# Second attention pass: TensorE adds the gathered rows of every chunk, in place of TensorE and VectorE in turn

### What is the reference?

```python
proj_s = feature @ W_s.T
proj_t = feature @ W_t.T
z = proj_s[src] + proj_t[dst]
z = jnp.where(z >= 0, z, NEG_SLOPE * z)
e = (z @ W_attn.T)[:, 0]
m = jax.ops.segment_max(e, src, num_segments=n)
e_exp = jnp.exp(e - m[src])
denom = jax.ops.segment_sum(e_exp, src, num_segments=n)
alpha = e_exp / denom[src]
msg = feature[src] * alpha[:, None]
agg = jax.ops.segment_sum(msg, dst, num_segments=n)
return agg @ W_fc.T + b_fc
```

### What does the change do?

In the second pass the last argument of `expand` is always true, so TensorE closes every chunk's sum with the identity product over the gathered rows. `add_rows` on VectorE is not called any more, and `take_score` reads every chunk's sum from PSUM.

```diff
                     if valid(it, r + 1):
-                        expand(pe, hbuf, tile_of(pe, dst_tile_i, it, r + 1), it, r + 1, uses2, CHUNKS, WSRC, r % 2 == 0)
+                        expand(pe, hbuf, tile_of(pe, dst_tile_i, it, r + 1), it, r + 1, uses2, CHUNKS, WSRC, True)
...
-                    if valid(it, r) and r % 2 == 0:
-                        add_rows(dve, WSRC, it, r, CHUNKS)
                     if valid(it, r - 1):
-                        take_score(dve, WSRC, it, r - 1, CHUNKS, r % 2 == 0, r // 2 + 1)
+                        take_score(dve, WSRC, it, r - 1, CHUNKS, True, 0)
```

### What does the profiler show before the change?

One profiled execution on the slowest core, in us unless ns is written; L12 is line 12 of the kernel. 1 busy time (PEld: TensorE's weight loads), 2 busy tenths in 40 slices (PEclk: granted clock), 3 DMA queues, 4 the chain that ended last, 5 costly groups with the idle time before them and its releaser, 6 DMA issues. The chain is left out here.

```text
span 5000.9 us, 95009 instructions
## 1 busy us (share of the span) xinstructions
PE 4271.1 (85%) x14285; PEld 2476.0 (50%) x14286; DVE 3294.6 (66%) x9212; ACT 1575.8 (32%) x5824; POOL 3120.6 (62%) x3147
## 2 busy tenths in 40 slices
PE   2999899948999988888978988789788999799996
PEld 1666555525555422222553334333347777576765
DVE  5676888867888657775345555566535666477775
ACT  5533222222222200000220001000026777566664
POOL 2884677736777447774037775677727777366664
PEclk9999999979999999999975566555679999899998
DMA  2100333333333357774023334333324333366665
GB/s 79 28 2 8 94 99 99 99 65 98 99 95 95 80 154 209 209 210 122 0 72 105 105 105 91 98 105 105 105 59 124 102 103 104 77 184 186 184 186 147
DMA packets 212830, 536.40 MB, mean 107 GB/s; under 512 B 57349, under 2 KB 88287, under 8 KB 212758
## 3 DMA queue, kind: packets, MB, share of 16 engines
q0 software_dynamic: 173600, 492.91, 36.4%
q1 hardware_dynamic: 35338, 41.28, 2.6%
q10 hardware_dynamic: 3820, 1.43, 0.1%
HBM read 501.79 MB, written 33.38 MB: 107 GB/s over the span
## 5 line engine op out<-in xcount | busy, mean ns | idle before, releaser
L891 POOL DMA_INDIRECT G<-table,stage x2080 | 2012.4, 968 | 1204.4 <-issue 662.7
L954 PE MATMUL bank<-G,sel 128*125 128x256 f32 (+2 forms) x4160 | 1847.2, 539 | 270.4 <-DMA G<-table,stage 155.2
L954 PEld LDWEIGHTS bank<-G,sel 128*125 128x125 f32 x4160 | 826.9, 228 | 1371.6 <-issue 495.6
L988 DVE TENSOR_TENSOR acc<-bank,acc 125x257 f32 (+2 forms) x1248 | 641.0, 514 | 459.4 <-PE bank L954 323.1
L1208 PE MATMUL bank<-G,acc 125*128 125x416 f32 x1600 | 719.1, 531 | 154.6 <-ACT acc L1244 83.2
L891 POOL DMA_INDIRECT G<-table_src,stage x416 | 402.4, 967 | 261.6 <-DVE stage L871 161.2
L863 ACT ACTIVATE stage<-src_idx 128x4 int32 (+1 forms) x416 | 82.6, 201 | 1505.8 <-PE bank L954 1466.8
L1244 ACT ACTIVATE acc<-acc,G 125x128 f32<-125x128 f32 x800 | 281.7, 392 | 782.9 <-DVE acc L1218 774.1
L891 POOL DMA_INDIRECT G<-table_pt,stage x416 | 406.4, 977 | 129.3 <-issue 127.1
L1208 PEld LDWEIGHTS bank<-G,acc 125*128 125x128 f32 x1600 | 270.0, 189 | 299.8 <-issue 179.1
L1519 DVE SCALAR_TENSOR_TENSOR G<-bank,wa_b 128x258 f32<-128x258 f32 x624 | 264.0, 423 | 206.6 <-PE bank L1503 198.4
(11 more groups left out here) (276 smaller groups left out, 5666.5 us busy)
## 6 DMA issues: line engine op xcount, KB each, us to landing
G<-table,stage POOLq DMA_INDIRECT x2080
G<-table_pt,stage POOLq DMA_INDIRECT x416
G<-table_src,stage POOLq DMA_INDIRECT x416
table<-acc SPq DMA_DIRECT2D x25, 250.0 KB
table<-acc SPq DMA_DIRECT2D x50, 125.0 KB
records_s<-acc POOLq DMA_INDIRECT x225, 2.7
table_pt<-hbuf SPq DMA_DIRECT2D x25, 126.0 KB
table_src<-acc SPq DMA_DIRECT2D x1, 3149.4 KB
```

The lines of the kernel that those rows point to most:

```text
L891: pool.indirect_dma_start(gathered(width, r), None, table, bass.IndirectOffsetOnAxis(ap=stage[:, r:r + 1], axis=0))\
L954: nc.tensor.matmul(bank[r % NPS][0:P, 0:width], sel[:, r % NSEL, :], gathered(width, r), start=True, stop=True).then_inc(summed, 1)
L988: nc.vector.tensor_tensor(row, summed_in, row, ALU.add).then_inc(added, 1)
```

### How long did it take before?

| | |
|---|---|
| median of 3 runs | 5005.49 us (5005.48 to 5007.48) |
| profiled execution, own time | 5002.66 us |
| its span | 5000.9 us |
| TensorE matmul busy (PE) | 4271.1 us, 85% |
| VectorE busy (DVE) | 3294.6 us, 66% |
| GpSimd busy (POOL) | 3120.6 us, 62% |
| ScalarE busy (ACT) | 1575.8 us, 32% |
| second attention pass | about 4370 to 4970 us of the span |

### What was expected?

The prediction took TensorE to bound the second pass: 416 chunks at no less than 1.41 us give 587 us, remaining waits make it about 1.45 us a chunk, 603 us, 11 us more than today; 5016 us forecast, range 5000 to 5034.

### What happened to the run time?

Change in run time: +0.32%.

With TensorE adding the gathered rows of every chunk the kernel takes 5021.48 us (median of 8 runs, 5016.61 to 5023.22), against 5005.48 us before (8 runs, 5002.19 to 5008.19). The ratio is 1.0032, with a 95% interval of 1.0021 to 1.0042: 16 us slower. The profiled execution's span is 5017.7 us, against 5000.9 us.

What follows compares the result with a forecast made beforehand.

Steps and rivals of the forecast that it cites:

- Afterwards TensorE bounds the pass, and no step is under 1.41 us: Second attention pass: with the identity pair in every chunk, each TensorE step takes at least 1.41 us, against 0.97 us without it.
- TensorE already set the pace before: Second attention pass before the change: TensorE sets the pace, busy 279.92 of 300 us, 1.42 us a chunk.
- The gain and the loss nearly cancel: Second pass: 416 chunks take 587 us without waits against 592 us today; with waits 603 us, 11 us more.
- The way to the other side: Second pass: nearly all waits vanish, including the last per group of four chunks; 5000 us, marginally below today's.
- The remaining waits come from the loop's boundaries and refills: Second pass after the change: 0.03 to 0.06 us of waits per chunk stay, from loop boundaries and refills behind them.
- The old waits come from the chain over VectorE: TensorE before the change: 0.23 us of waits and refills a chunk; waits come from a VectorE chain, and most go.
- VectorE's freed time buys nothing: VectorE in the second pass: losing 208 additions (86.9 us of durations) gains nothing, since it isn't the limit.

### Why was the prediction right on the time and wrong on two of its reasons?

**The main cause.** The change gives TensorE 208 more pairs of identity products of 0.44 us, 91 us of streaming, in a pass in which it was already the busiest engine (279.92 of 300 us), and most of that fits into time in which it had waited. TensorE's part of the change alone, with VectorE's addition kept, cost 36.5 us (5041.4 against 5004.9 us); the other 55 us, worked out and not measured by themselves, took the place of waits. VectorE's part alone, with the addition left out of the scores, gave 20.8 us back (4984.1 us). 36.5 - 20.8 = 15.7 us, and the whole change measured 16.0 us: the two parts add up, and the first is larger.

**Afterwards TensorE bounds the pass, and no step is under 1.41 us: right.** This came from reading the advance in the chain of waits (0.44 + 0.44 + 0.11 + 0.43), not the durations of single matmuls, which overlap. With the tile lookup taken out of the changed kernel TensorE was busy for 300.00 of 300 us at 1.414 us a chunk.

**TensorE already set the pace before: only in part.** From 4400 to 4900 us its products were 59.4% of the chain that ended last before the change, against 99.9% after it. A chunk took 1.41 us where TensorE's work was 1.19 us; the other 0.22 us were waits behind VectorE, ScalarE and the lookup, and the refills after them.

**The gain and the loss nearly cancel: right, with the size a little low.** I forecast 603 us for the pass, with 0.03 to 0.06 us of remaining waits per chunk, and 11 us more in all. The pass takes 601.6 us, 601.6 / 415 = 1.450 us a chunk, 0.036 us above the floor, and grew by 14.9 us. What was off is today's pass: I took 592 us for it, from the 1.42 us a chunk of one stretch, and it is 586.7 us. That the waits lie in the range is luck in part, since no row gave it and its cause was another. 5016 us were forecast, 5021.5 us measured. The way to the other side that I had named, nearly no waits and 5000 us, is what the changed kernel does without the lookup: 5004.8 us.

**The remaining waits come from the loop's boundaries and refills: wrong.** They come from the lookup of the tile number on TensorE: the expansion (`expand`) multiplies with the own rows of a tile whose number is loaded at run time, once per chunk, a sequence of 0.52 us in TensorE's sequencer. The weight load that needs it never begins less than 0.84 us after the load of the number. Without the lookup the changed kernel took 5004.8 us, 17 us less, and TensorE was never idle from 4600 to 4900 us, not even at the loop's boundaries, which come every 16 chunks. The refills are real (0.70 us for a pair behind a wait, not 0.44), but they follow the lookup's waits. I had seen "issue" in the chain of waits and passed over it. That label means only that no other engine is to blame; the line of the sequencer's own operations (L910) says what it was doing. The Trainium skill, "Runtime: NRT & Kernel Launch", section Instruction fetch mechanics, gives about 200 ns per register for the register loads that the runtime puts around a kernel, and calls loads round trips. The load here is the kernel's own and takes 302 ns in the trace, half as much again.

**The old waits come from the chain over VectorE: half of the truth.** Without the lookup and with nothing else changed, the kernel before took 4964.4 us, 40.5 us less; without VectorE's addition it took 20.8 us less. So the lookup counted for more than the addition, though the two overlap: the chain over VectorE is also what the lookup waits for. Longer TensorE steps hide the lookup. The clean pair for this is the changed kernel with full and with half the extra streaming, which differ in nothing else: the lookup cost 17 us at 1.41 us a step, and 43.4 us (5004.6 to 4961.2 us) at 1.31 us. In the kernel before, with 1.19 us on average but other waits beside it, it cost 40.5 us. Of the 75 us that the added products did not cost (91 - 16), the lookup accounts for about 24: without it in both kernels the same change costs 40.5 us (4964.4 to 5004.8 us) in place of 16.

**VectorE's freed time buys nothing: wrong.** It is not the busiest engine (231.69 of 300 us before), yet taking its addition away bought 20.8 us by itself and 20.0 us with TensorE's part in place (5041.4 to 5021.5 us). An operation on an engine with time to spare still lengthens a chain back to TensorE. The trace shows which: VectorE's addition of the gathered rows delays its later addition to `x`, the weighted sum on TensorE waits for that, and the lookup of the next step stands behind the weighted sum. With the addition of the gathered rows kept beside TensorE's part, the expansions whose lookup began at once after an addition to `x` were preceded by 35.1 us of idle time, without it by 17.4 us. My own text named that chain one paragraph earlier and did not give it a price. The total came out right because the gain from VectorE was inside the waits that I let vanish.

**Open.** The Trainium skill, "TensorE: Matmul & The Clock Gate", section Architectural detail, says that TensorE's queue holds 64 instructions and can pull weight loads ahead of matmuls in flight. The trace agrees for steps without a delay, where the weights of the next product load during the last one. The lookup is seen to have no such lead: of the 147 late expansions of the kernel after, 75 have a lookup that began within 0.06 us after VectorE's addition to `x`, and 33 one that began as soon after ScalarE's scaling of the features, the two things for which the weighted sum ahead of it waits. For the other 39, and for 163 of 240 in the kernel before, no such releaser was found, and no run moved the lookup to another place, so this reading rests on the trace alone. VectorE's own lookup of the tile, 5.0% of the chain before the change, was not taken out in any run.

### What carries over to other kernels?

Moving an operation to the engine that sets the pace costs its whole advance in the chain, less the waits that it fills; price both parts of a trade separately, because the relief of the other engine is real even when that engine is not the busiest. Idle time for "issue" before an instruction with a run-time address should send the reader to the sequencer's rows: a lookup there can be worth more than the operation that was moved. The change and the lookup interact, so the lookup should be dealt with first and the split between the engines decided again after that: without it, the alternating split is ahead by 40 us and not by 16. The runs without a lookup read the rows of a wrong tile; how much of their gain a lookup that is made a step earlier would give was not measured.

### What was not expected of the hardware?

- A register load of a tile number on TensorE took 302 ns (297 to 320), and with its register operations 0.52 us a chunk. The expansion's weights never began to load less than 0.84 us after its start. Taking the lookup away was worth 43.4 us over 416 chunks at TensorE steps of 1.31 us and 17 us at steps of 1.41 us.
- With no lookup in the way and half of the extra streaming, fp32 products of alternating shapes kept TensorE busy for 300.00 of 300 us beside a DMA share of 0.73. The weight loads, 266.68 us, all lay beside the matmuls.
